# A decoder layer on one core: the first batch gets a plan of its own, a second place for relative scores, and other queues for the first transfers

## The diff under test

Batch 0 is planned by a function of its own, `ahead_of_all`, from slot -88 on, with one head a slot and engines' jobs closer together; the other batches keep their plan. Batch 0 uses two places for relative scores, `qe` and four of the six tiles of `pr`, by turns. The inputs x and context of batch 0 and the first two weights go first on SyncE's queue, the other weights on ScalarE's, and the zero stores move from ScalarE's queue to GpSimd's, behind batch 0's `qksplit`, which moves from VectorE to GpSimd. The zeroing of `ks_raw` (64x12832) moves from GpSimd to VectorE. The other batches keep one place. The diff:

```diff
--- before.py
+++ after.py
@@ -62,24 +62,17 @@
         plan.setdefault(j, []).append((name, b, arg))
 
     QE0 = 13
-    for b in range(B):
+    def ahead(b):
         k0 = SLOTS * b - AHEAD
-        f0 = SLOTS * (b + 1)
         at(k0 - 28, "xload", b)
         at(k0 - 26, "cload", b)
         at(k0 - 20, "xT", b)
         at(k0 - 19, "qk", b)
         at(k0 - 19, "qksplit", b)
-        if b == 0:
-            at(k0 - 19, "fills", b)
         at(k0 - 18, "v", b)
         at(k0 - 14, "sqstore", b)
-        if b == 0:
-            at(k0 - 14, "estore", b)
         for g in range(NQ):
             at(k0 - 10 + 9 * g, "sqload", b, g)
-            if b == 0 and g == 0:
-                at(k0 - 9, "eload", b)
         for c in range(NCH):
             at(k0 + (11, 13, 22, 24)[c], "ctxT", b, c)
             at(k0 + (12, 14, 23, 25)[c], "kp", b, c)
@@ -101,12 +94,6 @@
                 at(q0 + 28, "so", b, g // 2)
             at(k0 + 68 + TT * g, "kload", b, g)
             at(k0 + max(79, 69 + TT * g), "qload", b, g)
-            m0 = SLOTS * b + TT * (g + 1) - LEAD
-            at(m0, "mT", b, g)
-            at(m0, "msplit", b, g)
-            at(m0 + 4, "mload", b, g)
-            if g % 2:
-                at(SLOTS * b + TT * (g + 1) + 1, "co", b, g // 2)
         at(k0 + 69, "soT", b)
         at(k0 + 70, "wp", b)
         at(k0 + 70, "dev1", b)
@@ -115,6 +102,65 @@
         at(k0 + 73, "cq", b)
         at(k0 + 73, "qsplit", b)
         at(k0 + 75, "qstore", b)
+
+    def ahead_of_all(z):
+
+
+        b, k0 = 0, -AHEAD
+        for name in ("xT", "qk", "qksplit", "pads", "fills"):
+            at(z, name, b)
+        at(z + 1, "v", b)
+        at(z + 1, "sqstore", b)
+        at(z + 1, "estore", b)
+        at(z + 2, "sqload", b, 0)
+        at(z + 2, "eload", b)
+        for c in range(NCH):
+            at(z + 1 + c, "ctxT", b, c)
+            at(z + 2 + c, "kp", b, c)
+            at(z + 2 + c, "ksplit", b, c)
+            at(z + 6 + c // 2, "vp", b, c)
+        for g in range(NQ):
+            q0 = z + 8 + 4 * g
+            for i in range(QH):
+                at(q0 + i, "qe", b, g * QH + i)
+                at(q0 + 8 + i, "sc", b, g * QH + i)
+                at(q0 + 8 + i, "sub", b, g * QH + i)
+                at(q0 + 10 + i, "pt", b, g * QH + i)
+            if g:
+                at(z + 8 + 4 * (g - 1) + (0, 5, 5)[g - 1], "sqload", b, g)
+            at(q0 + 2, "relstore", b, 2 * g)
+            at(q0 + 4, "relstore", b, 2 * g + 1)
+            at(q0 + (7, 5, 4, 4)[g], "biasload", b, g)
+            at(q0 + 14, "pv", b, g)
+            if g % 2:
+                at(q0 + 15, "so", b, g // 2)
+        at(z + 26, "kstore", b)
+        at(z + 29, "onesload", b)
+        at(z + 36, "soT", b)
+        at(z + 36, "wp", b)
+        at(z + 36, "dev1", b)
+        at(z + 37, "norm1", b)
+        at(z + 38, "x1T", b)
+        at(z + 39, "cq", b)
+        at(z + 39, "qsplit", b)
+        at(z + 40, "qstore", b)
+        for g in range(NQ):
+            at(z + 30 if g == 0 else k0 + 68 + TT * g, "kload", b, g)
+            at(z + 41 if g == 0 else k0 + max(79, 69 + TT * g), "qload", b, g)
+
+    for b in range(B):
+        if b == 0:
+            ahead_of_all(-AHEAD + 18)
+        else:
+            ahead(b)
+        f0 = SLOTS * (b + 1)
+        for g in range(NQ):
+            m0 = SLOTS * b + TT * (g + 1) - LEAD
+            at(m0, "mT", b, g)
+            at(m0, "msplit", b, g)
+            at(m0 + 4, "mload", b, g)
+            if g % 2:
+                at(SLOTS * b + TT * (g + 1) + 1, "co", b, g // 2)
         at(f0 + 2, "coT", b)
         at(f0 + 3, "xo", b)
         at(f0 + 3, "dev2", b)
@@ -236,6 +282,7 @@
         sk = sb("sk", [P, H, S], bf16)
         sv = sb("sv", [P, 2, ST, H, V1])
         qe = sb("qe", [P, ST, QH, S])
+        qe_of = [[qe[:], qe[:]] for b in range(B)]
         zp = sb("zp", [P, 2, ST, S])
         smx = sb("smx", [P, H, ST])
         pT = sb("pT", [P, QH, 2 * S])
@@ -270,12 +317,14 @@
         NPR = 6
         pr = sb("pr", [P, NPR, 2 * S])
 
-        first = pr[:, 4, :]
+        qe_of[0][1] = pr[:, 2:6, :].rearrange("p i s -> p (i s)").rearrange("p (t h s) -> p t h s", t=ST, h=QH)
         ones_rows = pr[0:NP, 0:2].rearrange("p i s -> p (i s)").bitcast(bf16)[:, 0:TP]
 
         ob = sb("ob", [P, 2, S])
         orec = sb("orec", [P, ST, 2 * QH])
         on = sb("on", [P, ST, 2, 2 * QH, HD])
+
+        first = ob[:, 0, :]
         oT = sb("oT", [P, S])
         y2 = sb("y2", [P, ST, D])
         st2 = sb("st2", [P, ST, 6])
@@ -352,7 +401,8 @@
         s_zero = sem("dispatch_zeroed")
         s_pad = sem("relative_pads_zeroed")
         s_zs = sem("self_stacks_zero_rows")
-        s_zk = sem("cross_stacks_zero_rows")
+        s_zk = sem("query_stack_zero_rows")
+        s_zks = sem("key_stack_zero_rows")
         s_x = [sem("x_loaded_even"), sem("x_loaded_odd")]
         s_ctx = sem("ctx_loaded")
         s_full = [sem("side_bank0_written"), sem("side_bank1_written")]
@@ -496,8 +546,10 @@
                 for c in range(NP):
                     sp.dma_start(estack[c:KR:NP, :],
                                  d_e[:, c].unsqueeze(1).to_broadcast([HD, NP, ST * S])).then_inc(s_est, 16)
+
+            def load_ones():
                 sp.wait_ge(s_ones, 1)
-                sp.wait_ge(s_zk, 2)
+                sp.wait_ge(s_zks, 1)
                 sp.dma_start(ks[KR:KM], ones_rows.unsqueeze(1).to_broadcast([NP, H, TP])).then_inc(s_onesk, 16)
 
             def store_part(b, scratch, part, c, done):
@@ -540,6 +592,8 @@
                     sp.dma_start(d_e, epart[:]).then_inc(s_ed, 16)
                 if name == "eload":
                     load_table()
+                if name == "onesload":
+                    load_ones()
                 if name == "sqstore":
                     for c in range(NP):
                         sp.wait_ge(s_sqp, 4 * b + (1, 3, 4)[c])
@@ -563,7 +617,8 @@
                     wait_past(sp, s_bias[g % 2], 32 * (2 * (b - 1) + g // 2 + 1))
                     for st in range(ST):
                         r0 = st * RZ
-                        sp.dma_start(d_rel[g, st, :, 2 * c:2 * c + 2, r0:r0 + S], qe[:, st, 2 * c:2 * c + 2, :]
+                        sp.dma_start(d_rel[g, st, :, 2 * c:2 * c + 2, r0:r0 + S],
+                                     qe_of[b][g % 2][:, st, 2 * c:2 * c + 2, :]
                                      ).then_inc(s_rel[g % 2][c], 16)
                 if name == "biasload":
                     g = arg
@@ -597,6 +652,8 @@
                 if name == "qload":
                     sp.wait_ge(s_qd, 16 * NP * (b + 1))
                     wait_past(sp, s_pv, TT * (NQ * (b - 1) + arg + 1))
+                    if b == 0 and arg == 0:
+                        sp.wait_ge(s_zk, 1)
                     load_by_first(b, qs, d_q, slice(arg * QH, (arg + 1) * QH), s_ql[arg])
 
                     sp.dma_start(qs[KR:KM, arg * QH:(arg + 1) * QH, :], qs[ZR:ZR + NP, arg * QH:(arg + 1) * QH, :]
@@ -614,10 +671,11 @@
                     for e in range(NW):
                         load_weights(e, e)
 
-            for i, w in enumerate([*w_self, *w_cross]):
-                sp.dma_start(wraw[:, i, :], w).then_inc(s_win, 16)
-            sp.dma_start(wr[:], w_router).then_inc(s_win, 16)
+            load_x(0)
+            for i in range(2):
+                sp.dma_start(wraw[:, i, :], w_self[i]).then_inc(s_win, 16)
             sp.dma_start(posr[:], pos_emb.rearrange("(r p) d -> p r d", p=P)).then_inc(s_win, 16)
+            load_ctx(0)
             for j in range(J0, J1):
                 for one in plan.get(j, ()):
                     job(*one)
@@ -663,8 +721,6 @@
             pool.wait_ge(s_const, NCONST)
             nc.gpsimd.memset(qs[ZB:P].rearrange("p h s -> p (h s)").bitcast(f32), 0.0).then_inc(s_zk, 1)
             pool.wait_ge(s_zk, 1)
-            nc.gpsimd.memset(ks_raw[ZB:P, :].bitcast(f32), 0.0).then_inc(s_zk, 1)
-            pool.wait_ge(s_zk, 2)
 
             steps = [0]
 
@@ -675,8 +731,19 @@
                 nc.gpsimd.tensor_tensor(rs, rs, minus_half[:, 0:rs.shape[1]], ALU.pow).then_inc(done, 1)
 
             def job(name, b, arg):
-                if name == "qksplit" and b:
+                if name == "qksplit":
                     split_qk(pool, nc.gpsimd, b, rest[:])
+                if name == "pads":
+
+                    for g in range(NQ):
+                        pool.dma_start(d_rel[g, 0, :, :, S:RW],
+                                       zeros[:, 0:QH * (RW - S)].rearrange("p (h r) -> p h r", h=QH)
+                                       ).then_inc(s_pad, 16)
+                        pool.dma_start(d_rel[g, 1, :, :, 0:RZ],
+                                       zeros[:, 0:QH * RZ].rearrange("p (h r) -> p h r", h=QH)).then_inc(s_pad, 16)
+                    for c in range(E * CAP // (5 * P)):
+                        pool.dma_start(d_disp[c * 5 * P:(c + 1) * 5 * P].rearrange("(p a) d -> p (a d)", p=P),
```

(35 more changed lines are left out.)

## The program it belongs to

```python
# self-attention, 16 heads of 8 channels, relative positions counted twice
q, k, v = heads(Wq), heads(Wk), heads(Wv)
att_rel_pos = einsum('bhsd,pd->bhsp', q, pos_emb_k)                 # p: 256 distances
att_pos = take_along_axis(att_rel_pos, clip(t - s, -128, 127) % 256, axis=3)
attn_val = einsum('bhsd,bhtd->bhst', q, k) + att_pos
att = softmax((attn_val + att_pos) / sqrt(8))
x = layernorm(x + merge(att @ v) @ Wp.T)
# cross-attention, 16 heads, 256 queries against 1601 context rows
x = layernorm(x + merge(softmax(q @ k.T / sqrt(8)) @ v) @ Wo.T)     # k, v from the context
# mixture of 8 experts, top 1, capacity 320, of 128 -> 512 -> 128
x = layernorm(x + moe(x))
```

## Where the time went without the edit

| what | before |
|---|---|
| median of three runs | 1084.06 us |
| the profiled execution's own time | 1085.02 us |
| its span in the trace | 1082.9 us |
| mean granted clock of TensorE | 0.955 of full speed |
| busy: TensorE, VectorE, ScalarE, GpSimd | 938.9, 738.9, 679.5, 394.0 us |
| first unit of row maxima read by VectorE | 127.71 us |

### Its profile

One profiled execution on the slowest core, in us unless ns is written; L12 is line 12 of the kernel. 1 busy time (PEld: TensorE's weight loads), 2 busy tenths in 40 slices (PEclk: granted clock), 3 DMA queues, 4 the chain that ended last, 5 costly groups with the idle time before them and its releaser, 6 DMA issues. The chain is left out here.

```text
span 1082.9 us, 23755 instructions
## 1 busy us (share of the span) xinstructions
PE 938.9 (87%) x8545; PEld 542.9 (50%) x8674; DVE 738.9 (68%) x1932; ACT 679.5 (63%) x1371; POOL 394.0 (36%) x551
## 2 busy tenths in 40 slices
PE   2557568999999999999999999999999999997593
PEld 1234335555655565556555655565556544443372
DVE  6022378677877787778777877788778888882353
ACT  1234335777777777776777778767876766676110
POOL 5445432452245324433443244324432210110155
PEclk9579799999999999999999999999999999999697
DMA  6484773376227632673276327641653111121320
GB/s 198 122 266 147 242 232 105 97 236 202 89 90 227 210 102 90 214 221 103 74 230 207 118 66 227 204 132 58 197 191 100 41 54 42 46 80 35 77 80 17
DMA packets 129751, 148.01 MB, mean 137 GB/s; under 512 B 13154, under 2 KB 115147, under 8 KB 127331
## 3 DMA queue, kind: packets, MB, share of 16 engines
q1 hardware_dynamic: 123555, 141.06, 41.6%
q10 hardware_dynamic: 4800, 3.42, 1.0%
q0 software_dynamic: 1280, 2.01, 0.5%
HBM read 91.28 MB, written 55.00 MB: 135 GB/s over the span
## 5 line engine op out<-in xcount | busy, mean ns | idle before, releaser
L911 DVE TENSOR_REDUCE mx<-bank 128x1 f32<-128x512 f32 x768 | 502.1, 686 | 134.1 <-PE bank L1105 107.0
L777 ACT ACTIVATE pr<-bank 128x512 f32<-128x512 f32 x832 | 469.1, 602 | 186.3 <-PE bank L1105 176.3
L1105 PE MATMUL bank<-qs,ks_raw 128*128 128x256 bf16 x1664 | 309.3, 273 | 14.1 <-issue 7.2
L1105 PE MATMUL bank<-ks_raw,qs 128*128 128x512 bf16 (+1 forms) x895 | 262.5, 330 | 16.2 <-DVE mx L911 12.1
L691 POOL TENSOR_TENSOR zp<-zp,smx 128x512 f32<-128x512 f32 x128 | 132.9, 1039 | 288.2 <-DVE smx L958 288.2
L1105 PE MATMUL bank<-pr,vb 128*9 128x256 f32 x3328 | 221.6, 380 | 1.7
L1105 PEld LDWEIGHTS bank<-qs,ks_raw 128*128 128x128 bf16 x1664 | 155.1, 98 | 107.6 <-ACT pr L777 23.6
L1105 PEld LDWEIGHTS bank<-ks_raw,qs 128*128 128x128 bf16 x1024 | 88.8, 97 | 149.9 <-DVE mx L911 113.8
L958 DVE CUSTOM_DVE_ANT_0 zp<-bank,bias_raw 128x256 f32<-128x256 f32 x256 | 97.8, 419 | 94.8 <-PE bank L1105 63.4
L1105 PEld LDWEIGHTS bank<-pr,vb 128*9 128x9 f32 x3328 | 68.9, 90 | 94.7 <-issue 37.9
L818 ACT ACTIVATE pT<-bank 128x512 f32<-128x512 f32 x128 | 76.8, 600 | 31.5 <-PE bank L1161 31.5
(11 more groups left out here) (181 smaller groups left out, 890.5 us busy)
## 6 DMA issues: line engine op xcount, KB each, us to landing
d_rel<-qe SPq DMA_DIRECT2D x128, 256.0 KB, 3.5
bias_raw<-d_rel SPq DMA_DIRECT2D x64, 512.0 KB, 4.6
ks_raw<-d_k SPq DMA_DIRECT2D x96, 300.8 KB
d_k<-kp SPq DMA_DIRECT2D x24, 401.0 KB, 5.2
ctxs<-in_ctx_dram SPq DMA_DIRECT2D x8, 768.0 KB, 5.3
sq<-d_sq SPq DMA_DIRECT2D x32, 144.0 KB
sk<-d_sk SPq DMA_DIRECT2D x96, 48.0 KB
qs<-d_q SPq DMA_DIRECT2D x32, 144.0 KB
```

The source lines that it names most:

```text
L777: nc.scalar.activation(pr[:, n % NPR, :], b_sc[n % 3][:, :], ACT.Exp, scale=SCALE).then_inc(s_ex, 1)
L911: nc.vector.tensor_reduce(mx4[:, h, st, c % NFC:c % NFC + 1], bank[:, 0:CH], AX, ALU.max).then_inc(s_mr, 1)
L1105: return nc.tensor.matmul(dst, lhsT, rhs, start=start, stop=stop, skip_group_check=shared)
```

## A guess before measuring

The prediction took the opening as bound by chained small jobs and DRAM round trips, the body by throughput; 5 + 12.5 - 3 = 14.5 us off, a little lost again, gave 1070 us, 8 times in 10 between 1058 and 1081 us.

## On the chip

Change in run time: +1.5%.

The changed kernel took 1101.64 us, the median of four runs (1099.09 to 1103.71), against 1084.98 us of the kernel before, measured in turn with it (four runs). The ratio is 1.0151, with a 95% interval of 1.0123 to 1.0179: 16.7 us slower.

The account below looks back on a forecast made before the run.

Parts of the forecast that it names:

- three stretches: Opening up to the first unit, cut at batch 0's first scores and its heads' end; 14.5 us off in sum.
- The first scores of batch 0, 5 us earlier: Opening up to batch 0's first scores on VectorE: from 56.26 us to about 51 us, 5 less.
- The sixteen heads, 12.5 us less: Batch 0's heads, 56.26 to about 104 us: 2.2 us a head instead of some 3.0, 35 us, 12.5 less.
- From the heads to the first unit, 3 us more: From 104 to 127.71 us: batch 1's work now behind batch 0's heads, from 24 to about 27 us.
- The body keeps its pace: Behind the opening: the body keeps its plan, bound by throughput, with only a little of the gain lost there.
- The way to the other side: Opening: GpSimd's work delayed by VectorE's memset, first bias near 65 us, batch 1 piling up; 1087 us; slower: chance 0.07.

## Looking back

### Why the prediction was wrong

The main cause of the slowdown is the order of one list of DMA issues. SyncE issues its transfers in the order of the plan, and each issue first waits for what that transfer needs. The new plan of batch 0 puts the loads of the query and key stacks of head groups 2 and 3 behind the bias loads of groups 1 and 2 in SyncE's list, and those wait for the relative scores to land in DRAM. TensorE stood still 15.52 and 12.43 us for the two stacks. With those loads alone put ahead, the kernel took 1086.15 us instead of 1101.64 us, 15.5 of the 16.7 us of the slowdown. The Trainium skill, "DMA: Bandwidth & Descriptors", says in its section "Anatomy of one DMA — SWDGE (gpsimd) path", in a note that names no queue, that the DMA engines don't wait on semaphores and that the wait is made on the issuing sequencer before it dispatches. The trace agrees: the transfer itself was short, issued from 54.48 us and used at 59.77 us, but its issue came after the 4.64 us in which SyncE stood at the bias load ahead.

The prediction cut the opening, up to the first unit of row maxima (127.71 us before), in three stretches and let the time move with their sum, 14.5 us less. The first unit came 14.28 us later. Of the 28.8 us between the two, 0.9 us are in the first stretch, 17.7 us in the second and 10.3 us in the third.

- **The first scores of batch 0, 5 us earlier.** Right in size, 4.14 us (52.12 against 56.26 us), but by luck. The prediction built on ScalarE's copy of the weights and VectorE's small operation. The copy did come 6.17 us earlier (9.81 against 15.98 us). That lead was lost before the relative scores: TensorE began them at 38.12 us against 33.48 us before. What the traces show in its place is again SyncE's list, where the stores of the first four heads no longer stood between stack loads: issued from 39.68 to 41.80 us, against 42.68 to 47.51 us before, and the bias load at 44.70 against 50.08 us. No run tests this apart.
- **The zero stores on GpSimd's queue.** They landed in time (the slowest 8.5 us after its issue; the issues ended at 27.33 us, the first relative store came at 39.68 us), but they held up GpSimd's first key split. Its input was ready at 20.00 us, and it began at 26.47 us; behind it ScalarE stood 6.39 us and TensorE 5.12 us in batch 0's context work, all of which now comes ahead of the relative scores. No run takes this wait away, so what it cost is open. Lines of ScalarE and GpSimd after the change:

```profile
19.51 0.49 ACT L829 COPY k<-bank 128x400 f32<-128x400 f32 x1 [2.63 <-PE bank L1178]
26.47 1.39 POOL L485 CAST kp<-k 128x400 bf16<-128x400 f32 x1
30.52 0.49 ACT L829 COPY k<-bank 128x400 f32<-128x400 f32 x1 [6.39 <-POOL kp L491]
```

- **The sixteen heads, 12.5 us less.** This is the step that failed. It took one head a slot, 2.2 us each, from GpSimd's busy time a head and from the second place for relative scores, and had no term for a wait in SyncE's list. After the change they took 52.8 us, from 52.12 to 104.93 us, against 47.6 us before. With the two stack loads moved ahead they took 36.3 us (53.41 to 89.70 us), or 2.3 us a head: the pace foreseen was right for a plan without this fault.
- **From the heads to the first unit, 3 us more.** Right in kind and too small by far: 23.8 us before, 37.1 us after, 13.3 us more, and 37.6 us with the stack loads mended. The prediction named it: batch 1's context projections and first relative scores would come behind batch 0's heads. What it left out is the round trip that hangs on these scores. In TensorE's order two of batch 1's scores stand ahead of the first unit; the second can't start until VectorE has added the bias to the first, and the bias needs a store and a load through DRAM. Before, the relative scores of batch 1's first four heads stood in the plan ahead of batch 0's query projection and ran in its shadow; their copies ended at 110.20 us. After, they stand behind it, and the copies ended at 124.19 us, 14.0 us later. SyncE's list added 3.8 us: the second pair's store waited behind a stack load, and the bias load went out 17.75 us later than before, though batch 0's query store was hardly later (116.42 against 115.64 us). SyncE's lines of before, then lines of SyncE, VectorE and TensorE of after:

```profile
114.39 0.91 SPq L581 DMA_DIRECT2D bias_raw<-d_rel  x2
115.64 2.01 SPq L504 DMA_DIRECT2D d_q<-qp  x3
```

```profile
116.42 2.00 SPq L556 DMA_DIRECT2D d_q<-qp  x3
...
124.67 0.89 SPq L620 DMA_DIRECT2D d_rel<-qe  x2
...
128.64 0.89 SPq L620 DMA_DIRECT2D d_rel<-qe  x2
132.14 0.91 SPq L636 DMA_DIRECT2D bias_raw<-d_rel  x2
...
138.29 0.42 DVE L1031 CUSTOM_DVE_ANT_0 zp<-bank,bias_raw 128x256 f32<-128x256 f32 x1 [20.66 <-DMA bias_raw<-d_rel]
139.13 0.61 PE L1178 MATMUL bank<-sk,sq 128*128 128x256 bf16 x2 [4.96 <-DVE smx L1031]
```

- **Experiments on that wait.** With batch 1's first relative scores, their stores and bias load ahead of batch 0's query store, on top of the mended stack loads, the bias load went out at 102.29 us, the first unit came at 122.85 instead of 127.33 us, and the kernel took 1080.41 us, 5.7 us less. Moving batch 1's context transposes, key projections and key splits beside batch 0's heads instead made the kernel slower, 1093.47 us, and left the stretch at 38.9 us. So 4.5 us of the 13.8 us that the mended plan loses in this stretch are shown to hang on that round trip. The rest is open: the next wait, on TensorE 6.50 us for a copy into the single place of batch 1's relative scores, was seen and not taken away.
- **The body keeps its pace.** Right: from the end of the first group's row maxima to the end of the last group's it took 816.4 us both times.
- **The way to the other side.** The prediction named a late first bias, held up by GpSimd's zero stores and key splits under VectorE's long memset, with batch 1's work piling up, at 1087 us. The first bias was early, not late, though the zero stores did hold up the key splits, as told above. The second half of it, what piles up ahead of the first unit, did happen, but was not the main cause. VectorE's memset of `ks_raw`, 10.75 us, ran while GpSimd issued its zero stores and did its first split, with only one cast of 1.39 instead of 0.52 us to show for it.

With batch 0's heads 14.2 us earlier than before and the third stretch 13.8 us longer, the mended plan ends where the old one did: 1086.15 us, ratio 1.0009. So the compact plan did shorten what it was made of, and its gain was given back in the join to the next batch. The parts of the change (the plan, the second place, the moved queues and the moved memset) were never run one by one, so what each gave is not known.

### What to carry to other kernels

An engine that issues DMAs in order is an engine with a list: when jobs are packed closer, walk its list as well, and put each load that needs nothing ahead of each transfer that must wait for something to land. An engine with little busy time can set the pace, since its waits appear on others, here as TensorE's idle time before `sk<-d_sk`. And when one stage of a pipeline is compacted, look at what ran beside its old, longer form: it has to be planned into the gap again, or the join takes back what the stage gave.

### What the runs showed of the hardware

- A GpSimd operation held up a VectorE one until it ended; VectorE's long memset did not do so to GpSimd. Before, the 8x255 operation on VectorE started at 11.95 us beside GpSimd's memset (5.44 to 16.23 us) and ended at 16.37 us, 4.42 us; without that memset it took 0.34 us. The two operations ahead of it, which read PSUM, took 0.28 and 0.27 us beside the same memset. With the memset of the same size on VectorE, GpSimd's 128x400 subtraction beside it took 0.94 us, as elsewhere. The Trainium skill, "SBUF — State Buffer", section "SBUF: two separate sides", calls the port pair that the two share an exclusive lock that the first to start holds for its whole instruction; on VectorE's side it names operations in a two-port mode or with two SBUF inputs. The 4.42 us agree with a lock; in which mode that operation ran, no run shows. Its section "Who interferes with whom" says that a VectorE instruction with at most one SBUF input outside the two-port modes doesn't contend, which agrees with the memset on VectorE.
- The twelve zero stores kept GpSimd issuing for 8.3 us, from 19.05 to 27.33 us, and its first key split began at 26.47 us, 6.5 us after its input was ready. From ScalarE, before, the same twelve took 11.1 us, from 3.56 to 14.66 us.
- Idle time that the trace puts down to a DMA can be time in which nobody had issued it: the first stack load took 5.3 us from issue (54.48 us) to use (59.77 us), while TensorE stood 15.52 us for it. Only SyncE's own timeline shows the other 10.2 us.
